# Dequantising feed-forward weights in turns during the retention rows, with layer norm on ScalarE and memory scores on 512-column products

### What does this kernel compute?

```python
x = layernorm(x + retention(x))      # q, k, v, gate, 8 heads, decay, group norm, mish gate, wo
x = layernorm(x + memory_read(x, ctx, mask))  # softmax(x ctx^T / sqrt(D)), masked, times ctx
x = layernorm(x + ffn(x))
# ffn:
w_up = ((w_up_q - 7.5) * repeat(w_up_scale, 64, axis=1)).T
x2 = relu(x1 @ w_up + b_up + x1 @ w_up_lora_a @ w_up_lora_b)
w_down = ((w_down_q - 7.5) * repeat(w_down_scale, 64, axis=1)).T
y2 = x2 @ w_down + b_down + x2 @ w_down_lora_a @ w_down_lora_b
```

### What was edited?

The 32 pieces are made by a new class, `Stock`, in four turns (L) during the gate, v and output products of each of the first eight projection rounds. A turn is spread over the engines: TensorE makes the rank-16 product in a bank of the projections, ScalarE copies it to SBUF and writes high parts, VectorE scales, GpSimd adds and writes low parts. Finished pieces go to a scratch tensor in DRAM. The up weights are read back in eight transfers after the last projections, the down weights in eight at the start of the feed-forward phase. The layer norm of a retention row, its scaling and shift, moves from VectorE to ScalarE; GpSimd makes its offset.

The scores against the memory change form. Before, 128 tokens of x were the stationary tile and the 64 context rows moved, in float32. Now the high and low parts of the context together are the stationary tile and the high and low parts of x move, 512 columns at a time. The result is copied, transposed, and its two halves added.

```diff
+PASS_BOTH = [("ST", 0), ("ST", 1), ("ST", 2), ("G", 0), ("V", 0), ("ST", 3), ("G", 1), ("V", 1), ("L", 0), ("G", 2),
+             ("V", 2), ("L", 1), ("G", 3), ("V", 3), ("L", 2), ("L", 3)]
...
-THEN_BOTH = [("G", 0), ("V", 0), ("ST", 3), ("T", 0), ("T", 1), ("G", 1), ("T", 2), ("V", 1), ("T", 3), ("G", 2),
-             ("T", 4), ("V", 2), ("T", 5), ("G", 3), ("T", 6), ("V", 3), ("T", 7)]
...
+THEN_BOTH = [("G", 0), ("V", 0), ("ST", 3), ("T", 0), ("T", 1), ("G", 1), ("T", 2), ("V", 1), ("L", 0), ("T", 3),
+             ("G", 2), ("T", 4), ("V", 2), ("L", 1), ("T", 5), ("G", 3), ("T", 6), ("V", 3), ("L", 2), ("T", 7)]
...
+class Stock:
...
+        self.q, self.w = sb("pc_q", [P, 512], I32), sb("pc_w", [P, NP, 512])
+        self.l_raw, self.l_st = sb("pc_l_raw", [LK, P + 512]), sb("pc_l_st", [LK, P + 512], F32R)
+        self.l_sum = sb("pc_l_sum", [P, 512])
+        self.hl = sb("pc_hl", [P, 2, 512], F32R)
...
+    def at(self, b, i):
+        return (b + 1) * NP + i
+    def load_q(self, sp, n):
+        wait(sp, self.scaled, n)
+        sp.dma_start(self.q[:, :], self.qs[n]).then_inc(self.q_in, 16)
+    def load_s(self, sp, n, slot):
+        wait(sp, self.lo_done, n - 3)
+        for r in range(P // QB):
+            sp.dma_start(self.w[r * QB:(r + 1) * QB, slot, :],
+                         self.ss[n, r:r + 1, :].to_broadcast([QB, 512])).then_inc(self.s_in[slot], 16)
+    def load_lora(self, sp, n):
+        wait(sp, self.st_lo, 2 * n)
+        sp.dma_start(self.l_raw[:, :], self.ls[n]).then_inc(self.l_in, 16)
+    def store(self, sp, n):
+        sp.wait_ge(self.lo_done, n + 1)
+        sp.dma_start(self.wsc[n].rearrange("a p c -> p a c"), self.hl[:, :, :].bitcast(F32)).then_inc(self.stored, 16)
+    def split_lora(self, act, n):
+        act.wait_ge(self.l_in, 16 * (n + 1))
+        self.nc.scalar.activation(self.l_st[:, :], self.l_raw[:, :], ACT.Copy).then_inc(self.st_hi, 1)
+    def split_lora_lo(self, pool, n):
+        pool.wait_ge(self.st_hi, n + 1)
+        for half, (at, cols) in enumerate(((L_AT[1], slice(0, P)), (L_AT[2], slice(P, P + 512)))):
+            rows = slice(at, at + R)
+            self.nc.gpsimd.tensor_tensor(self.l_st[rows, cols], self.l_raw[rows, cols],
+                                         self.l_st[rows, cols].bitcast(F32), ALU.subtract).then_inc(self.st_lo, 1)
+            pool.wait_ge(self.st_lo, 2 * n + half + 1)
+    def product(self, pe, n, bank):
+        pe.wait_ge(self.st_lo, 2 * (n + 1))
+        self.nc.tensor.matmul(bank[:, :], self.l_st[:, 0:P], self.l_st[:, P:P + 512],
+                              start=True, stop=True).then_inc(self.l_done, 1)
+    def read_product(self, act, n, bank, pas_read):
+        act.wait_ge(self.l_done, n + 1)
+        wait(act, self.summed, n)
+        self.nc.scalar.activation(self.l_sum[:, :], bank[:, :], ACT.Copy).then_inc(pas_read, 1)
+    def scale(self, dve, b, i):
+        n = self.at(b, i)
+        dve.wait_ge(self.q_in, 16 * (n + 1))
+        dve.wait_ge(self.s_in[i], 16 * 2 * (b + 2))
+        self.nc.vector.scalar_tensor_tensor(self.w[:, i, :], self.q[:, :], -7.5, self.w[:, i, :],
+                                            ALU.add, ALU.mult).then_inc(self.scaled, 1)
+    def add(self, pool, n, slot, pas_read, read):
+        pool.wait_ge(self.scaled, n + 1)
+        pool.wait_ge(pas_read, read)
+        w = self.w[:, slot, :]
+        self.nc.gpsimd.tensor_tensor(w, w, self.l_sum[:, :], ALU.add).then_inc(self.summed, 1)
+    def hi(self, act, n, slot):
+        act.wait_ge(self.summed, n + 1)
+        wait(act, self.stored, 16 * n)
+        self.nc.scalar.activation(self.hl[:, 0, :], self.w[:, slot, :], ACT.Copy).then_inc(self.hi_done, 1)
+    def lo(self, pool, n, slot):
+        pool.wait_ge(self.hi_done, n + 1)
+        self.nc.gpsimd.tensor_tensor(self.hl[:, 1, :], self.w[:, slot, :], self.hl[:, 0, :].bitcast(F32),
+                                     ALU.subtract).then_inc(self.lo_done, 1)
...
+                def turn(i):
+                    n = stock.at(b, i)
+                    left = (NP if more else 0) + NP - 1 - i
+                    if left >= 1:
+                        stock.load_q(sp, n + 1)
+                    if left >= 3:
+                        stock.load_s(sp, n + 3, (i + 3) % NP)
+                    if not (first and i == 0):
+                        stock.store(sp, n - 1)
+                    if left >= 2:
+                        stock.load_lora(sp, n + 2)
...
+                if ret and not (isinstance(b, int) and b == 0):
+                    sp.wait_ge(x1_done, b)
+                    sp.dma_start(x1s[b - 1].rearrange("(c p) n -> p c n", p=P), x_tok[:, :, :]).then_inc(x1_out, 16)
+                    sp.wait_ge(x1_out, 16 * b)
+                if ret:
+                    sp.dma_start(x_tok[:, :, :], x[b].rearrange("(c p) n -> p c n", p=P)).then_inc(xtok_in, 16)
                 if proj:
-                    sp.dma_start(x_tok[:, :, :], x[b + 1].rearrange("(c p) n -> p c n", p=P)).then_inc(xtok_in, 16)
-            run(sp, part)
+                    for i in range(NP):
+                        turn(i)
+                else:
+                    sp.wait_ge(g_done, NP * B)
+                    sp.wait_ge(v_done, NC * B)
+                    sp.wait_ge(stock.stored, 16 * 2 * NF)
+                    for k in range(NK):
+                        for a, w in enumerate((w1_h, w1_l)):
+                            sp.dma_start(w[:, k, :].rearrange("p (f c) -> p f c", f=4).bitcast(F32),
+                                         wsc[4 * k:4 * k + 4, a].rearrange("f p c -> p f c")).then_inc(up_in, 16)
...
                     bank = pass_bank(b, ret, proj, (what, n))
                     if what == "ST":
                         head_stats(b, n, bank)
+                    elif what == "L":
+                        stock.product(pe, stock.at(b, n), bank)
                     elif what == "V":
                         project_v(b + 1, n, bank)
                     else:
...
                 for c in range(NC):
                     if ret:
                         project_out(b, c)
+                        if proj and c == 2:
+                            stage("L", 3)
                     if proj and c < NC - 1:
                         chunk_state(b + 1, c, pass_base(b) + order.index(("V", 3)) + 1)
...
+                def turn(i, bank):
+                    n = stock.at(b, i)
+                    stock.read_product(act, n, bank, pas_read)
+                    if more or i < NP - 1:
+                        stock.split_lora(act, n + 1)
+                    if not (first and i == 0):
+                        stock.hi(act, n - 1, (i - 1) % NP)
...
-                if not proj:
-                    prep.hi_parts(act, PIECES_AT_NORM + sum(PIECES_AT_OUT))
                 if more:
                     act.wait_ge(x_in, 16 * (b + 2))
                     act.wait_ge(g_done, NP * (b + 2))
                     for k in range(NK):
                         nc.scalar.activation(x_h[:, k, :], x_raw[:, k, :], ACT.Copy).then_inc(xs_hi, 1)
-                elif proj:
-                    act.wait_ge(g_done, NP * B)
-                    prep.split_small(act)
+                if ret:
+                    if proj:
+                        stage("L", 3)
+                    act.wait_ge(lnrs_done, b + 1)
+                    for c in range(NC):
+                        last = nc.scalar.activation(x_tok[:, c, :], x_tok[:, c, :], ACT.Identity, bias=ln_nb[:, c:c + 1],
+                                                    scale=ln_rs[:, c:c + 1])
+                    last.then_inc(x1_done, 1)
...
+                nc.vector.tensor_scalar(ln_nm[:, :], ln_mv[:, :, 0], -1.0, None, ALU.mult)
                 nc.vector.tensor_scalar(ln_ve[:, :], ln_mv[:, :, 1], EPS, None, ALU.add).then_inc(lnve_done, 1)
-                dve.wait_ge(lnrs_done, b + 1)
-                for c in range(NC):
-                    last = nc.vector.tensor_scalar(x_tok[:, c, :], x_tok[:, c, :], ln_mv[:, c, 0:1],
-                                                   ln_rs[:, c:c + 1], ALU.subtract, ALU.mult)
-                last.then_inc(x1_done, 1)
...
-                if not proj:
-                    prep.dequantise(dve, PIECES_AT_NORM)
                 if proj:
                     for p in range(1 if ret else 0, NP):
                         finish_gate(b + 1, p, link)
+                        stock.scale(dve, b, p - 1 if ret else p)
...
                 if ret:
                     layer_norm(b, link)
+                    if proj:
+                        stock.scale(dve, b, NP - 1)
...
+                def turn(i):
+                    n = stock.at(b, i)
+                    if not (first and i == 0):
+                        stock.lo(pool, n - 1, (i - 1) % NP)
+                        pool.wait_ge(stock.lo_done, n)
+                    else:
+                        pool.wait_ge(rot_done, NC)
+                    if more or i < NP - 1:
```

(72 more changed lines are left out.)

### What does the profiler show before the change?

One profiled execution on the slowest core, in us unless ns is written; L12 is line 12 of the kernel. 1 busy time (PEld: TensorE's weight loads), 2 busy tenths in 40 slices (PEclk: granted clock), 3 DMA queues, 4 the chain that ended last, 5 costly groups with the idle time before them and its releaser, 6 DMA issues.

```text
span 1485.4 us, 19707 instructions
## 1 busy us (share of the span) xinstructions
PE 1424.7 (96%) x7360; PEld 1169.3 (79%) x7360; DVE 823.4 (55%) x1512; ACT 395.5 (27%) x676; POOL 232.3 (16%) x199
## 2 busy tenths in 40 slices
PE   8999999999999998665999999999999999999998
PEld 6788888888888887453888888888888888888886
DVE  5787878787878787959225234243252342432513
ACT  4322223232323232213222222222222222222221
POOL 3120202020202022336102001001020010010200
PEclk9999999999999999665999999999999999999999
DMA  6000101010111113646001002002010020020000
GB/s 240 29 1 32 54 31 53 31 53 35 50 32 53 36 44 91 180 113 180 29 1 40 28 0 67 0 0 67 0 39 28 0 67 0 0 67 0 28 1 29
DMA packets 40637, 67.95 MB, mean 46 GB/s; under 512 B 9184, under 2 KB 9312, under 8 KB 40448
## 3 DMA queue, kind: packets, MB, share of 16 engines
q1 hardware_dynamic: 40608, 67.56, 14.4%
HBM read 51.82 MB, written 15.73 MB: 45 GB/s over the span
## 4 chain that ended last, share of the span: by engine, by line
PE 53%; DVE 2%; issue 1%; DMA 0%; SPq 0%; ACT 0%; POOL 0%; POOLq 0%; DVEq 0%
PE pup L1025 8%; PE pup L1026 8%; PE pup L1027 8%; PE pdn L1025 8%; PE pdn L1027 8%; PE pdn L1026 8%; PE pxa L1046 2%; PE pxa L1076 1%; PE pxa L1038 1%; DVE w_new L232 1%; PE pxa L1066 0%; PE pxa L1067 0%; DMA mask_s<-in_mask 0%; DVE x_tok L1299 0%; PE pxa L1054 0%
## 5 line engine op out<-in xcount | busy, mean ns | idle before, releaser
L1214 DVE TENSOR_TENSOR hid_l<-hid,hid_h 128x512 fp32r<-128x512 f32 x128 | 94.9, 742 | 446.7 <-ACT hid_h L1174 446.5
L1173 ACT ACTIVATE hid<-pup,bup_s 128x512 f32<-128x512 f32 x128 | 88.1, 688 | 523.8 <-PE pup L1027 523.8
L1025 PE MATMUL pdn<-wd_h,hid_h 128*128 128x512 f32 x512 | 206.2, 403 | 0.0
L1025 PE MATMUL pup<-x_h,w_h 128*128 128x512 f32 x512 | 202.7, 396 | 0.0
L1026 PE MATMUL pup<-x_h,w_l 128*128 128x512 f32 x512 | 202.4, 395 | 0.0
L1026 PE MATMUL pdn<-wd_h,hid_l 128*128 128x512 f32 x512 | 202.3, 395 | 0.0
L1027 PE MATMUL pdn<-wd_l,hid_h 128*128 128x512 f32 x512 | 202.2, 395 | 0.0
L1027 PE MATMUL pup<-x_l,w_h 128*128 128x512 f32 x512 | 202.0, 395 | 0.0
L761 DVE RECIPROCAL sc_T<-sc_T 128x512 f32<-128x512 f32 x32 | 107.1, 3347 | 16.1 <-ACT sc_T L648 16.1
L1025 PEld LDWEIGHTS pup<-x_h,w_h 128*128 128x128 f32 x512 | 96.6, 189 | 22.7
L1027 PEld LDWEIGHTS pdn<-wd_l,hid_h 128*128 128x128 f32 x512 | 96.0, 187 | 23.3
(11 more groups left out here) (197 smaller groups left out, 2500.2 us busy)
## 6 DMA issues: line engine op xcount, KB each, us to landing
x_tok<-in_x SPq DMA_DIRECT2D x8, 1024.0 KB, 5.3
out<-z_out SPq DMA_DIRECT2D x30, 256.0 KB, 2.1
x_raw<-in_xT SPq DMA_DIRECT2D x7, 1024.0 KB, 7.0
x_scratch<-x_tok SPq DMA_DIRECT2D x7, 1024.0 KB, 4.4
x_tok<-x_scratch SPq DMA_DIRECT2D x7, 1024.0 KB, 5.5
x_raw<-in_qup SPq DMA_DIRECT2D x16, 256.0 KB, 4.8
qk_tok<-in_sup SPq DMA_DIRECT2D x32, 128.0 KB, 5.1
x2b<-in_qdn SPq DMA_DIRECT2D x16, 256.0 KB, 4.0
```

The source lines that it names most:

```text
L1025: nc.tensor.matmul(dst, lh, rh, start=first, stop=False)
L1173: nc.scalar.activation(hid[:, f % 2, :], pup[f % 2][:, :], ACT.Relu, bias=bup_s[:, f:f + 1])
L1214: return nc.vector.tensor_tensor(dst, a, hi.bitcast(F32), ALU.subtract)
```

### How long did it take before?

| | before |
|---|---|
| time, median of 3 runs | 1488.75 us (1488.38 to 1489.47) |
| profiled execution, its time | 1487.14 us |
| its span | 1485.4 us |
| TensorE matmul busy | 1424.7 us, 96% |
| VectorE busy | 823.4 us, 55% |
| ScalarE busy | 395.5 us, 27% |
| GpSimd busy | 232.3 us, 16% |
| mean granted TensorE clock | 0.968 of full speed |

### What was predicted before the run?

The prediction took TensorE to bound the kernel nearly everywhere except the seam between phases, where it waits for VectorE. Terms -22 - 9 + 7 + 8 = -16 us gave 1473 us, range 1452 to 1493.

### What happened to the run time?

Run time went up by 2.0%.

The kernel became slower: 1519.2 us (median of 4 runs, 1516.82 to 1520.29) against 1489.11 us, a ratio of 1.020 with a 95% interval of 1.0182 to 1.0217. The profiled execution has a span of 1517.6 us against 1485.4, 32.2 us more.

A forecast was written before the change was run, and what follows sets the result against it.

The forecast's parts named there:

- a seam 22 us shorter: Between the phases, VectorE makes weights while TensorE waits; taking them out was estimated to save 22 us.
- 9 us off the feed-forward rows: Memory scores in seven feed-forward rows: 3.7 us a row of TensorE come to 2.4 us, saving 9 us.
- 15 us more in the eight projection rounds that got turns: Retention rows pay: 7 us of TensorE for added products plus 8 us of allowed stall.
- hidden latency that stays: At the seam, much of VectorE's 27.8 us was said to hide softmax, layer norm, transposes and group norm.
- The up weights, 8 MB read back from DRAM: Said to land beside the last retention row, the seam's queues being busy only 0.61 of the time.
- I allow 1 us of stall a row, 8 us in all: Retention rows: allowance beside extra ScalarE passes, a GpSimd chain of three and product banks read in turn; 8 us.
- 0.9 us for four more products: Retention rows: four added products a row cost TensorE 0.9 us, 7 us in all.
- the other side: Retention rows: turn chain over 6.7 us stalls TensorE 5 us each, 40 us in all, near 1505; slower given 0.15.

### Why was the prediction wrong?

The forecast was 1473 us, from a seam 22 us shorter, 9 us off the feed-forward rows, and 15 us more in the eight projection rounds that got turns. Measured were 1519.2 us. The gains came, and came out larger than forecast; the price of the turns was 72.9 us instead of 15.

The seam between the phases, where weights had been made while TensorE idled, was estimated 22 us shorter. From the last retention row's first statistics to the first memory read it became 29.3 us shorter, 96.2 to 66.8 us. The forecast held that much of VectorE's weight work there (27.8 us in the rows that were quoted) had hidden latency that stays. That was put too high: between these marks VectorE had 39.1 us less to do, all changes together, and 29.3 us came back. The up weights, 8 MB read back from DRAM, did not hold the first feed-forward row up: TensorE's list of waits has none for them.

The memory scores were to save 9 us in seven rows. A feed-forward row fell from 98.68 to 97.43 us, 1.25 each, which would be 8.8 in seven. The stage gave 11.6, since the first of its seven intervals fell by 3.95 us, having lost the last down pieces as well.

The step that failed is "I allow 1 us of stall a row, 8 us in all", beside 0.9 us for four more products. A retention row went from 74.15 to 81.7 us on average, 7.5 more, 45.1 in six; row 6, with the last projection round, took 7.3 more, and the first projection round, which the sum did not price by itself, 20.5 more. In a row the parts are 3.8 us of TensorE idle at the third rank-16 product, about 2.3 us behind it at the lower clock, 0.9 us for four products, and 0.5 us that were not traced.

The main cause in the rows is the order in which one queue issues transfers. The product's operand has one buffer. Its load could go out at 297.0 us in the row looked at, when GpSimd's split had freed the buffer; it went out at 300.93, because the same queue first had to wait for VectorE to scale a tile, load the next tile and scales, and store a finished piece. The product then stood at the end of a landing, a split on ScalarE, and two passes on GpSimd. Moving store and operand load ahead of the tile load, with nothing added or removed, gave 1474.15 us, a ratio to before of 0.990 (0.9885 to 0.9918), and rows of 76.3 us, with the load out 0.2 us behind the free buffer in a row looked at and the third product 0.28 us late: a change of order is worth 45 us of the 1519.2, more than the whole loss. Moving the operand load alone gave only 1498.22 us, because the store, pushed back, then held the chain up in its place: ScalarE waited 8.3 us for stores in one row.

That the new order ends near the forecast's 1473 us is in part luck: with that order the eight rounds still cost 29.3 us more than before, not 15, and the seam and the feed-forward rows gave 41.0 us, not 31.

The forecast named the other side as a chain of passes per turn longer than the 6.7 us between turns, for 5 us a row and 1505 us. It had the stall right in kind and near in size, and in the rows it had wrong what makes the chain long. Had ScalarE and GpSimd been too slow by themselves, the new order could not have helped; with it they do the same passes and a row is 2.2 us longer than before in all. The forecast looked at the passes of each engine and at who reads whose result, and did not walk through the transfer queue's program, which has waits of its own.

The first round is another matter. Its turns stand one v projection and two groups of transposes apart, about 3.7 us (an estimate from twelve products 0.23 us apart, the rank-16 product and 0.36 us for a group), while its four products came 7.6 to 8.8 us apart. No run brought this round back with its turns in place: with both transfers moved ahead it still took 92.1 us, with one operand loaded once and used for all products 91.0, and without turns 78.1, against 76.4 before. Without the first round's turns alone the kernel took 1500.17 us. TensorE's waits there, other than one of 6.5 us at the start that before has too, grew from 2.2 to 12.3 us; its granted clock, 1.00 before, was 0.84, 0.67, 0.84 and 0.72 in the four windows of 10 us from 50 to 90 us, which accounts for at most 9.3 us (an estimate: these means take in idle stretches). Which pass or transfer of the chain is worth most in that round was not tried, and whether it is the passes or the transfers that are too long for these gaps stays open: with one operand no product was late, but ScalarE still waited 7.3 us for stores.

The lower clock behind the wait shows in the windows of the row looked at: granted 1.00 up to the wait, 0.50 from 309.1 to 314.3 us, 1.00 after it; these are the two levels, 2.4 and 1.2 GHz. Products started 0.43 us apart instead of 0.23. The Trainium skill's page "TensorE: Matmul & The Clock Gate" (Part 1: The HAM clock gate) says that the throttled clock is the default and that activity releases it; the trace agrees, with 3.8 us of idleness at the fall and products running when the clock rose again.

The layer norm on ScalarE was given no price in the forecast. ScalarE waits 7.5 us for it in a row, at a point where no work of TensorE hangs on it; rows of 76.3 us with it in place leave it at most the 2.2 us above before, of which 0.9 are the products, unless something else in the change made the rows faster. It was not tried by itself.

### What carries over to other kernels?

When work is spread into the gaps of a TensorE-bound loop, write down for each new product when its operand can be there, back to the issue of its load, and read the transfer queue's program as one more engine that works in order: what waits for another engine there holds up everything written below it, as the wait for VectorE did here, and each issue ahead takes its own time. Issue first what stands in a chain to TensorE and last what has slack, and move the whole chain's transfers together: here moving one pushed the next back, and the two together gave 45 us where one gave 21. Price the loop's first round apart from its steady rows, where the gaps are shorter.

### What did the runs show of the hardware?

One wait of 3.8 us in a row of 74 cost about 6 us: nine products of the output projection took 3.94 us at the granted clock of 0.50, where nine at 0.23 us take 2.1, and the product and transposes ahead of them 1.30 instead of 0.84 us. With the operand load alone moved ahead, a wait of 2.4 us remained in one row looked at, and the granted clock of the rows stayed at 1.00.

The Trainium skill's page "DMA: Bandwidth & Descriptors" (Issuing engines are not separate DMA queues) says that issuing transfers from several engines saves only the issuing time, usually small beside the transfer. Here it was not small: of the 3.9 us from the free buffer to the operand load's issue, 2.6 went by while the tile, two rows of scales and the store were issued (0.34, 1.17 and 0.43 us, with the gaps between), and 1.3 before that until VectorE was done; the load itself took 3.6 us to land. No run here issued from a second engine.
